# Twelve row buffers, a 42/30 split of the expert pairs, and four tiles transposed inside the gather

## The edit

The row buffers go from 8 to 12; the four new ones lie where `ring2` was. The first round takes 42 pairs and the second 30, in place of 36 each, and the Y transposes begin after the 27th pair of a round instead of the 24th. The loads of V start with pair 54 instead of 46. The transposes of the first two pairs of a round are put between the two halves of the gather. `xin` moves behind `obuf`, and its first two loads wait for the last Y transpose.

```diff
-    SLOTS = 8
+    SLOTS = 12
+    MAIN_SLOTS = 8
+    FIRST_PAIRS = 42
...
-    Y_AFTER = 23
-    V_AFTER = SLOTS + 2
+    Y_AFTER = 26
+    V_AFTER = SLOTS
...
+            with ExitStack() as sw:
+                sb_in(sw)("pad3", [P, B * P])
+                xs_more = [sb_in(sw)(f"xs{i}", [P, 2, ROW]) for i in range(MAIN_SLOTS, SLOTS)]
...
-                xs = [sb(f"xs{i}", [P, 2, ROW]) for i in range(SLOTS)]
+                xs = [sb(f"xs{i}", [P, 2, ROW]) for i in range(MAIN_SLOTS)] + xs_more
...
-            xin = [sb(f"xin{i}", [P, B, D]) for i in range(2)]
             yin = [[sb(f"yin{r}_{i}", [P, B, D]) for i in range(2)] for r in range(RANKS)]
             obuf = [sb(f"obuf{i}", [P, B, D]) for i in range(2)]
+            xin = [sb(f"xin{i}", [P, B, D]) for i in range(2)]
...
+        def pairs_of(j):
+            return range(FIRST_PAIRS) if j == 0 else range(FIRST_PAIRS, RANKS * PAIRS)
+
+        def uses(s):
+            return len(range(s, RANKS * PAIRS, SLOTS))
...
-                k = n - PAIRS - V_AFTER
+                k = n - FIRST_PAIRS - V_AFTER
...
+            sp.wait_ge(y_full, len(Y_PARTS) * NJ)
             for k in range(2):
                 load_x_again(k, k)
             for s in range(SLOTS):
-                sp.wait_ge(ys_sent[s], RANKS * PAIRS // SLOTS * 32)
-            sp.wait_ge(y_full, len(Y_PARTS) * NJ)
+                sp.wait_ge(ys_sent[s], uses(s) * 32)
...
-                for n in range(j * PAIRS, (j + 1) * PAIRS):
+                for n in pairs_of(j):
                     send_back(n)
...
-                keep_xs(j * PAIRS)
-                for n in range(j * PAIRS, (j + 1) * PAIRS):
-                    if n + 1 < (j + 1) * PAIRS:
+                pairs = pairs_of(j)
+                keep_xs(pairs[0])
+                for n in pairs:
+                    if n + 1 in pairs:
                         keep_xs(n + 1)
                     weigh(n)
...
                     if c % (BLK // 2) == BLK // 2 - 1:
                         ins.then_inc(blocks_gathered, 1)
+                    if c == BLK // 2 - 1:
+                        for n in pairs_of(j)[0:2]:
+                            xs_transpose(n)
...
-                xs_transpose(j * PAIRS)
-                for n in range(j * PAIRS, (j + 1) * PAIRS):
-                    if n + 1 < (j + 1) * PAIRS:
+                pairs = pairs_of(j)
+                for n in pairs:
+                    if n + 1 in pairs[2:]:
                         xs_transpose(n + 1)
                     experts(n)
-                    part = n - j * PAIRS - Y_AFTER
+                    part = n - pairs[0] - Y_AFTER
```

## The program it belongs to

```python
xn = layernorm(x)
# attention, H = 128: for every token, in order
A = A - outer(Au, Au) / (1 + u.Au)      # u = k / |k|, Au = A @ u, z = Au / (1 + u.Au)
M = M + outer(v, (k.q) * z)
o = M @ q
# experts
gate = softmax(xn @ Wg + bg); top 2 of 8, renormalised
y = sum over the chosen e of gate_e * (We[e] @ xn + be[e])
out = x + (o @ Wo.T + bo) + y
```

## Where the time went without the edit

| what | value |
|---|---|
| median of 3 runs | 779.62 us |
| profiled execution, its own time | 779.68 us |
| its span | 777.9 us |
| mean granted TensorE clock | 0.967 |
| PE busy | 706.9 us (91%) |
| DVE, ACT, POOL busy | 515.4, 416.3, 409.4 us |
| chain that ended last | PE 68%, DVE 11%, DMA 5%, ACT 4%, issue 4%, POOL 3% |
| loads `xs<-rows` | 144, 129 KB each, 3.0 us from issue to landing |
| scatters `ys<-xs` | 144, 3.3 us from issue to landing |

### Profiler output for the unedited kernel

One profiled execution on the slowest core, in us unless ns is written; L12 is line 12 of the kernel. 1 busy time (PEld: TensorE's weight loads), 2 busy tenths in 40 slices (PEclk: granted clock), 3 DMA queues, 4 the chain that ended last, 5 costly groups with the idle time before them and its releaser, 6 DMA issues.

```text
span 777.9 us, 16465 instructions
## 1 busy us (share of the span) xinstructions
PE 706.9 (91%) x5389; PEld 601.3 (77%) x5389; DVE 515.4 (66%) x1214; ACT 416.3 (54%) x962; POOL 409.4 (53%) x445
## 2 busy tenths in 40 slices
PE   5889898968999998999899899998998897999995
PEld 3566665657997998798787677887785675999994
DVE  5788868699549756986499642453799241656665
ACT  4678758648569547972045445442254445444431
POOL 3004777577788779500267777100277766244432
PEclk9999999989999999999789999999699999999998
DMA  9512654302322270000255666300078865799997
GB/s 288 203 41 76 185 170 143 109 15 102 106 76 76 87 221 8 2 2 3 64 155 172 191 205 208 97 0 0 22 229 251 275 204 170 240 293 288 318 307 222
DMA packets 96894, 113.24 MB, mean 146 GB/s; under 512 B 8908, under 2 KB 87352, under 8 KB 96568
## 3 DMA queue, kind: packets, MB, share of 16 engines
q1 hardware_dynamic: 83000, 74.43, 33.0%
q0 software_dynamic: 13824, 37.91, 13.4%
HBM read 59.71 MB, written 52.59 MB: 144 GB/s over the span
## 4 chain that ended last, share of the span: by engine, by line
PE 68%; DVE 11%; DMA 5%; ACT 4%; issue 4%; POOL 3%; SPq 3%; DVEq 0%; ACTq 0%; POOLq 0%
PE pYb L1758 11%; PE qb L1580 7%; PE bank L1691 5%; PE bank L1683 4%; PE pU L1818 3%; PE pP L1809 3%; PE pYb L1746 3%; PE bank L1678 3%; PE bank L1729 3%; PE pP L1783 2%; DVE Vr L1370 2%; POOL ys L868 2%; PE bank L1701 2%; PE tx L1571 2%; PE pPT L1849 2%
## 5 line engine op out<-in xcount | busy, mean ns | idle before, releaser
L868 POOL DMA_INDIRECT ys<-xs x144 | 150.5, 1045 | 80.9 <-ACT xs L916 48.6
L1758 PE MATMUL pYb<-we_sb,xsT 128*128 x576 | 147.6, 398 | 5.7 <-issue 3.6
L727 POOL DMA_INDIRECT rows<-ring,place x128 | 126.6, 989 | 43.7 <-issue 42.4
L1758 PEld LDWEIGHTS pYb<-we_sb,xsT 128*128 128x128 f32 x576 | 103.1, 195 | 31.8 <-issue 20.5
L916 ACT ACTIVATE xs<-pYb,xs 128x256 f32<-128x256 f32 x144 | 60.5, 471 | 87.2 <-PE pYb L1758 87.2
L1580 PE MATMUL qb<-wq,qx 128*128 128x392 f32 x256 | 91.3, 506 | 5.9 <-DVE qkv L1168 5.8
L1370 DVE SCALAR_TENSOR_TENSOR Vr<-bank,twoI 128x512 f16<-128x512 f32 x123 | 74.7, 679 | 12.3 <-PE bank L1678 12.3
L1580 PEld LDWEIGHTS qb<-wq,qx 128*128 128x128 f32 x256 | 48.0, 195 | 40.2 <-issue 9.0
L916 ACT ACTIVATE xsT<-pYb 128x512 f32<-128x512 f32 x72 | 43.0, 598 | 62.1 <-PE pYb L1746 62.0
L897 POOL TENSOR_TENSOR xin<-xin,yin 128x1024 f32<-128x1024 f32 x16 | 38.5, 2404 | 63.2 <-DMA xin<-in_x 57.9
L916 ACT ACTIVATE Xr<-bank 128x512 f16<-128x512 f32 x100 | 56.8, 611 | 13.8 <-PE bank L1691 11.4
(11 more groups left out here) (242 smaller groups left out, 1598.6 us busy)
## 6 DMA issues: line engine op xcount, KB each, us to landing
xs<-rows SPq DMA_DIRECT2D x144, 129.0 KB, 3.0
yin<-ys SPq DMA_DIRECT2D x32, 512.0 KB, 5.8
ring<-in_x SPq DMA_DIRECT2D x16, 512.0 KB, 8.7
xin<-in_x SPq DMA_DIRECT2D x16, 512.0 KB, 6.5
out<-obuf SPq DMA_DIRECT2D x16, 512.0 KB, 3.6
v_dram<-qkv SPq DMA_DIRECT2D x16, 256.0 KB
GR<-v_dram SPq DMA_DIRECT2D x16, 256.0 KB
ys<-xs POOLq DMA_INDIRECT x144, 3.3
```

What stands on the lines that cost most here:

```text
L727: gp.indirect_dma_start(rows[r], bass.IndirectOffsetOnAxis(ap=place[:, q, r, t:t + 1], axis=0), ring[q % 3][:, t, columns(r)], None).then_ ...
L868: gp.indirect_dma_start(ys[r], bass.IndirectOffsetOnAxis(ap=xs[slot][:, t, id_of(r)].bitcast(I32), axis=0), xs[slot][:, t, x_of(r)], None) ...
L1758: ins = mm(pYs[n % 2][:, t], xsT[n % 2][:, t, c], we_sb[:, c, bass.ds(at, D)], start=(c == 0), stop=(c == DC - 1))
```

## A guess before measuring

It took GpSimd's scatters, with eight buffers, to hold TensorE back. Terms of +3.5 and +2 us in round one, -16.3 and -1.5 us in round two sum to about -12 us: 767.5 us, between 760 and 776 us.

## Timing with the edit

Run time went down by 1.2%.

| | before | after |
|---|---|---|
| median | 779.04 us (777.69 to 780.66, 4 runs) | 770.26 us (767.86 to 771.64, 4 runs) |
| ratio, with its 95% interval | | 0.9883 (0.985 to 0.9916) |
| span of the profiled execution | 777.9 us | 769.9 us |
| panel updates begin (end of round one) | 484.65 us | 491.00 us |
| first scatter of round two | 558.51 us | 564.99 us |

The account below looks back on a forecast made before the run.

Parts of the forecast that it names:

- What bounds the rounds: Both rounds: GpSimd's scatters need about 2.5 us a pair, TensorE unhindered 2.17; eight buffers let TensorE run only a little ahead.
- Round one grows by 5.5 us: Round one: 3.5 us more for 42 pairs at 2.17 us, plus 2 us net delay in the gather.
- 3.5 us for six more pairs at TensorE's own pace: Round one: 42 pairs at 2.17 us, plus 11 us for slow-clock start and Y transposes, make 102 us.
- 2 us for the stall in the gather: Round one's gather: the second pair's late load holds the second half some 3 us, a net delay of 2 us.
- Round two ends 17.8 us sooner after its own start: Round two: 16.3 us less for six fewer pairs and about 1.5 us less for fewer starved sends.
- 16.3 us for six pairs at 2.71 us: Round two: six fewer pairs, each at round one's measured 2.71 us of scatters, end it 16.3 us sooner.
- 1.5 us for fewer starved sends: Round two's scatters on GpSimd: fewer sends left starved, gaining about 1.5 us.
- What the six moved pairs are worth: Between the rounds: round one pays 3.5 us for the six pairs at 2.17 us each, round two gives back 16.3 us.
- The way to the other side that the prediction named: Round one: loads at 2.8 us a pair set the pace, it grows 17 us, time 784 us; slower had chance 0.07.
- save about 0.7 us a round: Gather of each round: the transposes moved into it save about 0.7 us a round, but stall in round one.

## Looking back

### Why the prediction came out within its range, and where steps of it failed

The main cause is the four more row buffers. With twelve buffers alone, both rounds at 36 pairs and the transposes behind the gather, the kernel took 770.51 us, a ratio of 0.9867 (0.9835 to 0.9898) to the kernel before; the whole change took 770.26 us (0.9883). With the split of 42 and 30 pairs alone, on eight buffers, it took 782.43 us (1.0018, interval 0.9999 to 1.0037); the same kernel with twelve buffers took 769.9 us (0.9863).

The prediction was 767.5 us, 12 us less than before; measured were 8.8 us less. Its direction, its range and its main mechanism held. Some of its terms came near by errors that cancel, as the points below say.

- **What bounds the rounds.** The prediction said that eight buffers let TensorE run only a little ahead of GpSimd's scatters, which need about 2.5 us a pair against TensorE's 2.17. Right. In round one SyncE waited 13.4 us for scatters to land, and TensorE 3.1 us for loads; with twelve buffers alone SyncE waited 2.3 us, the profile shows no wait of TensorE for a load, and TensorE left the round at 478.02 us instead of 484.65. GpSimd's own 72 sends of round one took as long as before (97.0 us instead of 97.4); what TensorE runs ahead there costs nothing, since GpSimd sends the rest under the panel updates. In round two GpSimd then starts 6.5 us sooner (551.97 instead of 558.51 us) and its 72 sends have fewer gaps, 96.5 us instead of 99.3: the last scatter ends 9.3 us sooner. The Trainium skill says in Perfetto Trace Analysis, Optimization Strategy, that a gap that repeats on the engine that should be full can mean too few buffers for the next tile. The runs with eight and twelve buffers agree, 780.11 against 770.51 us.
- **Round one grows by 5.5 us** (3.5 us for six more pairs at TensorE's own pace, 2 us for the stall in the gather). Measured 6.0 us, from the gather's start to the panel updates (114.9 us instead of 108.9).
- **Round two ends 17.8 us sooner after its own start** (16.3 us for six pairs at 2.71 us, 1.5 us for fewer starved sends). Measured 18.1 us (99.3 us of scatters became 81.2), but the two terms were off in opposite directions, and that the sum fits is luck. The fewer gaps gave 2.8 us (99.3 to 96.5 us with twelve buffers alone). The six pairs gave 15.3 us (96.5 to 81.2), 2.55 us a pair. The 2.71 us were an average of round one, whose sends followed one another at gaps of about 0.3 us already; part of its rows were longer than the 0.96 us of most (up to 1.73 us), and these stay in the round when pairs leave it.
- **What the six moved pairs are worth.** Here the sum hides who earns it: the prediction counted what the moved pairs give back and left the buffers inside the 2.17 us a pair of round one. What the pairs give back is won only if round one doesn't pay the same. With eight buffers it nearly did: from the gather's start it took 14.3 us more, round two's scatters took 15.0 us less, and the last of them ended 0.3 us from where it did before. With twelve buffers, the transposes behind the gather both times, the split moved the start of round two's scatters by 11.7 us and shortened them by 15.0 us, so that the last one ended at 645.15 us instead of 648.50. In the times that can't be told: 769.9 against 770.51 us.
- **The way to the other side that the prediction named** (loads that pace round one at 2.8 us a pair, 784 us). The price was misread: it was taken from a row of 52 loads in 73.27 us, in which SyncE also waits 12.4 us for buffers. The first 16 loads, which fill the eight buffers and wait for none, went out in 17.93 us, 1.12 us each or 2.24 us a pair. The kernel with the split alone came near that time, 782.43 us, but its loads were held up by scatters that had yet to land (SyncE waited 13.5 us in round one), not by their own pace.
- **The step that failed: the transposes moved into the gather would "save about 0.7 us a round".** They save nothing. In round one the second pair's load lands after the first half is gathered, and the first expert product starts 14.8 us after the gather's start instead of 13.1. This 1.7 us is near the 2 us of delay that the prediction set, but its parts differ: the second half began 3.3 us after the first had ended, of which 1.12 us was the wait for the load and the rest the transposes themselves. In round two the first product came after 13.2 us, against 12.9 us with the transposes behind the gather. The wait for ScalarE's copy that the move takes away (0.77 us in round one with the transposes behind the gather) is replaced by 0.98 us in round one and 0.80 us in round two, between VectorE's copy and the first product, in which the trace shows no wait. Where they come from stays open.
- **What was missing: the last stage.** The prediction put nothing for it. From the last scatter to the end the profile shows 120.1 us before and 123.7 us after, so 3.6 of 11.6 us were given back. Some 1.3 us of that lie ahead of the first store of the output (13.8 us after the last scatter before, 15.0 after). There TensorE, done well ahead of the scatters, waited 5.95 us for gates that GpSimd stages behind them, and went on at the lower clock. With the gates staged ahead that wait was gone, the granted clock stayed at 1.00 until the first store, and that store came 13.4 us after the last scatter; but the kernel took 771.02 us (0.9882, interval 0.9856 to 0.9908), so that the times don't show the 1.6 us. The other 2.3 us lie behind the first store, 106.4 us before and 108.7 us after, and 107.2 to 107.7 us in the four other kernels. The stage was longest, 124.8 us, in the kernel with the split alone, where TensorE reached it only 1.1 us before the last scatter ended; so the wait for gates isn't all of it. Each of these figures is from one execution, and what sets them apart these runs don't show; it stays open.

### What to carry to other kernels

Where one buffer goes through load, compute and an indirect store, count its way round until the store has landed, and set the number of buffers by how far the fast engine can run ahead of the slow one before a stage in which the slow one is idle. Moving work from one round to another pays only the difference of its prices in the two rounds: here, in the traces, about 0.6 us a pair with twelve buffers and next to nothing with eight, and in the times nothing that could be told. Before a price is read off a long row, look whether waits lie inside it. Before work is put into a gap, look whether its data has arrived by then.

### What the runs showed of the hardware

- A scatter's row on GpSimd is 0.96 us in the median of the changed kernel, but its buffer is free only when it has landed, 3.1 us from issue in the median; in the chain of the run with the split alone 4.39 us of landing stand behind such a row. The Trainium skill says in Perfetto Trace Analysis, DMA Instruction — SWDGE (GPSIMD), that such a row ends when the descriptors are written and not when the data has moved; these rows agree.
- The granted clock of TensorE was 1.00 up to 644 us of the changed kernel and 0.50, the lower of its two levels (1.2 GHz), from 645 to 649 us. TensorE had stood idle since 641.25 us, waiting for the staged gates. Its eight products of 128x128 after that wait took 1.92 us; the same products before, at a granted clock of 1.00, took 1.06 us.

The second multiply of the last stage on VectorE in the changed kernel (timeline) took 2.58 us, where the other fifteen of its kind took 0.67 to 0.69 us, beside an addition of GpSimd whose operands lie in SBUF too:

```profile
653.57 2.37 POOL L908 TENSOR_TENSOR xin<-xin,yin 128x1024 f32<-128x1024 f32 x1 [5.49 <-DMA yin<-ys]
653.91 2.58 DVE L1528 TENSOR_TENSOR Vs<-GR,SD 128x512 f32<-128x512 f32 x1
```

It ends 0.55 us after GpSimd's addition, about as if it had begun with that one's end. With twelve buffers alone the same multiply began 1.29 us into the addition and took 1.62 us; with the transposes behind the gather it began 0.65 us into it and took 2.27 us. It ended 0.55 and 0.56 us after the addition. The Trainium skill says in SBUF — State Buffer, SBUF: two separate sides, that the two engines take turns at one pair of ports for whole instructions when VectorE reads two operands from SBUF and GpSimd reads SBUF as well. These rows agree.
